# A two-layer graph attention kernel with its second layer in three staggered steps, and its first layer's sums in two halves

## Chip, core and metric

The kernel runs on one core of a Trainium2 chip. The metric is device time in microseconds (us) for one whole execution; lower is better. The core has TensorE (PE in the profile; PEld are its weight loads), VectorE (DVE), ScalarE (ACT), GpSimd (POOL) and SyncE (SP), each with a queue of its own, and they run at the same time, tied by semaphores that the kernel sets by hand. TensorE shows two clock levels, 1.2 and 2.4 GHz.

## What is computed

A graph of 50,000 nodes with 128 features each and 12,500 edges. Two blocks follow each other, each with a residual and a layer norm. Cut to what matters:

```python
def gat_layer(x, W, a, src, dst, n_nodes, concat):
    h = x @ W
    s_src = h @ a[:f];  s_dst = h @ a[f:]
    score = s_src[src] + s_dst[dst]
    edge_e = exp(-leaky_relu(score, 0.2))
    rowsum = segment_sum(edge_e, src)
    msg = segment_sum(edge_e[:, None] * h[dst], src)
    h_prime = msg / (rowsum[:, None] + 1e-16)
    return elu(h_prime) if concat else h_prime

# block 0: eight heads of 64 features (W1), concatenated, then one layer of 128 (W2)
x_ = concat([gat_layer(x, W1[i], a1[i], src, dst, N, True) for i in range(8)])
h = gat_layer(x_, W2, a2, src, dst, N, False)
h = where(deg == 0, x, h)
x = layernorm(x + elu(h))
# block 1: messages over the edges whose cosine similarity passes, then a two-layer network
agg = segment_sum(relu(x[src] + edge_attr) * mask, dst)
x = layernorm(x + relu(((1 + eps) * x + agg) @ W1 + b1) @ W2 + b2)
```

Everything is float32 outside the sorting and comparing of keys.

## The kernel before

The edges are sorted by source node first (counting matmuls and indirect writes, to about 285 us of the profiled execution). Then they lie in 125 partitions of 100 edges, and are worked off in 25 turns (TURNS = 25) of U = 4 columns, so one turn is 500 edges. Edges of one source are summed by a matmul with a 0/1 matrix: `same` tells which edges of this column have the same source, `carry` adds the running sum `agg` of the column before. The running sum makes the columns a chain: matmul pair into PSUM, copy to `agg` by ScalarE, next matmul pair.

**First attention layer** (lines 684 to 735 on GpSimd, 1010 to 1095 on VectorE, 1383 to 1470 on TensorE, 1645 to 1734 on ScalarE). GpSimd gathers the rows of x for both ends of each edge (L697). TensorE transposes them, makes the scores (L1394) and the 512 features of the eight heads (`heads`, L1400). ScalarE makes the weights of all four columns by one exponential per turn (`exp_scores`, L1654, into `esc`, 32 columns wide). VectorE multiplies features with weights (`message`, L1013, into `msg`). `add_up` on TensorE sums both: four calls of matmul, with 512 columns of messages into bank 6 (L1411, L1412) and with 8 columns of weights into bank 7 (the same two lines). A float32 matmul call appears in the trace as two instructions. `copy_agg` copies both banks (L1658, L1659). `mean` divides (L1019 to L1023), `elu` and a second projection follow (L1419, L1426), and GpSimd writes the result out (L707). Beside this, the layer norm of the nodes without edges runs in pieces, in chunks of 512 nodes: `a_sum_of` (L909, L911), statistics (L916), and `a_norm_of` on ScalarE (L1595).

**Second attention layer** (`get_g`, `put_x1` and `layer2` on GpSimd; `layer2` on VectorE, TensorE and ScalarE). GpSimd gathers four columns of projected rows (L744) and later scatters four columns of results (L754): eight indirect DMAs per turn. VectorE does, in this order and waiting in place: messages of this turn (L1142), the norm's bias of the turn before (L1137), the 0/1 matrices of the next turn (L1007, L1008), a wait for the four sums of this turn, the mean (L1149 to L1153), the scores of the next turn (L1129 to L1133), a wait for ScalarE's exponential, the residual sum (L1160, L1163), statistics and moments (L1167, L1172). `msg2` and `agg2` have one buffer each. TensorE does the keys of the next turn (L1376) and four pairs of matmuls (L1488, L1489), each of them waiting for ScalarE's copy of the pair before (L1753).

After it come the edge messages of block 1 (GpSimd at 12 indirect DMAs per turn, L795 and L809) and the network over all nodes. `pipelined` unrolls turns 0 and 1 and the last three, and loops over the rest.

Of the kernel before, what the change touches and what calls it, by code (L numbers as in the profile page):

```python
# [14 lines left out]
def build_gnn(nc, x, src, dst, edge_attr, W1g, a1g, W2g, a2g, W1m, b1m, W2m, b2m, epsm, out):  # L15
# [30 lines left out]
    with ctx:  # L46
# [177 lines left out]
        same_of = (same[:], msg[:, 0].rearrange("p (u e) -> p u e", u=U))  # L224
        carry_of = (carry[:], msg[:, 1].rearrange("p (u e) -> p u e", u=U))
# [52 lines left out]
        msg2 = sb("msg2", [P, U, D + 1])  # L278
        agg2 = sb("agg2", [P, U, D + 1])
# [331 lines left out]
        def _(pool):  # L611
# [162 lines left out]
            with pool.Fori(0, TURNS // 2 - 1) as pair:  # L774
                for half in range(2):
                    layer2(pair * 2 + (1 + half), 1 - half, None)
            layer2(TURNS - 2, 1, None)
            layer2(TURNS - 1, 0, None)
# [65 lines left out]
        def _(dve):  # L844
# [165 lines left out]
            def message(turn, j):  # L1010
                dve.wait_ge(esc_ready, turn + 1)
                dve.wait_ge(h_psum, turn * U + (j + 1))
                v.tensor_tensor(msg[:, j % 2].rearrange("p (h f) -> p h f", h=HEADS),  # L1013
                                pb[4 + j % 2][0:P, :].rearrange("p (h f) -> p h f", h=HEADS),
                                esc[:, j].unsqueeze(2).broadcast_to([P, HEADS, FH]), ALU.mult).then_inc(msg_ready, 1)

            def mean(turn, j):
                dve.wait_ge(agg_ready, turn * U + (j + 2))
                v.tensor_scalar(rsum[:, j], agg[:, j, HEADS * FH:], 1e-16, None, ALU.add).then_inc(rsum_step, 1)  # L1019
# [3 lines left out]
                v.tensor_tensor(hp[:, j % 2].rearrange("p (h f) -> p h f", h=HEADS),  # L1023
                                agg[:, j, 0:HEADS * FH].rearrange("p (h f) -> p h f", h=HEADS),
                                rsum[:, j].unsqueeze(2).broadcast_to([P, HEADS, FH]), ALU.mult).then_inc(hp_ready, 1)
# [113 lines left out]
            def layer2(turn, k, use):  # L1139
                dve.wait_ge(e2_ready, turn + 1)  # L1140
                for j in range(U):
                    last = v.tensor_scalar(msg2[:, j, 0:D], g[:, k, j, 0:D], msg2[:, j, D:D + 1], None, ALU.mult)  # L1142
                last.then_inc(msg_ready, 1)
                if not isinstance(turn, int) or turn > 0:
                    l2_bias_of(turn - 1, 1 - k)
                if not isinstance(turn, int) or turn < TURNS - 1:
                    same_keys(turn + 1, 1 - k, turn + (TURNS + 2))
                dve.wait_ge(agg_ready, (turn * U) + (T + U + 1))
                v.tensor_scalar(rs2[:, 0], agg2[:, :, D], 1e-16, None, ALU.add).then_inc(rsum_step, 1)  # L1149
# [3 lines left out]
                v.tensor_tensor(h2[:], agg2[:, :, 0:D], rs2[:, 1].unsqueeze(2).broadcast_to([P, U, D]),  # L1153
                                ALU.mult).then_inc(hp_ready, 1)
                if not isinstance(turn, int) or turn < TURNS - 1:
                    scores2_of(turn + 1, 1 - k, use + k)
# [17 lines left out]

            same_keys(0, 0, TURNS + 1)
            scores2_of(0, 0, 0)
            pipelined(dve, layer2)
            l2_bias_of(TURNS - 1, 0)

# [63 lines left out]
            def edge_messages(turn, k):  # L1243
# [4 lines left out]
                for j in range(U):  # L1248
                    last = v.tensor_scalar(msg2[:, j, 0:D], ea[:, k, j], 0.0, simt[:, 1, j:j + 1], ALU.max, ALU.mult)  # L1249
# [60 lines left out]
        def _(pe):  # L1310
# [92 lines left out]
            def add_up(turn, j):  # L1403
                if j == 0:
                    pe.wait_ge(same_ready, turn + 2)
                    pe.wait_ge(esc_ready, turn + 1)
# [73 lines left out]
            def layer2(turn, k, use):  # L1480
# [4 lines left out]
                for j in range(U):  # L1485
                    pe.wait_ge(agg_ready, turn * U + (T + j + 1))
                    o = pb[3][0:P, 0:D + 1]
                    te.matmul(o, same_of[k][:, j], msg2[:, j], start=True, stop=False)  # L1488
                    te.matmul(o, carry_of[k][:, j], agg2[:, (j - 1) % U], start=False, stop=True).then_inc(agg_psum, 1)  # L1489
# [14 lines left out]
            def edges(turn, k, use):  # L1504
# [6 lines left out]
                for j in range(U):  # L1511
                    for i in range(U):
                        last = te.matmul(pb[k][0:P, j * D:(j + 1) * D], same4[:, k, i, j * P:(j + 1) * P], msg2[:, i, 0:D],  # L1513
# [42 lines left out]
        def _(act):  # L1556
# [95 lines left out]
            def exp_scores(turn):  # L1652
                act.wait_ge(lr_ready, turn + 2)
                a.activation(esc[:], lr[:], ACT.Exp, scale=-1.0).then_inc(esc_ready, 1)  # L1654

            def copy_agg(turn, j):
                act.wait_ge(agg_psum, turn * U + (j + 1))
                a.copy(agg[:, j, 0:512], pb[6][0:P, :])  # L1658
                a.copy(agg[:, j, 512:], pb[7][0:P, 0:HEADS]).then_inc(agg_ready, 1)  # L1659
# [16 lines left out]
            def layer1_first(turn, k, use):  # L1676
# [4 lines left out]
                exp_scores(turn)  # L1681
                copy_agg(turn, 0)

            def layer1(turn, k, use):
# [17 lines left out]
                copy_agg(turn, 1)  # L1702
                copy_xx(turn, 0)
# [18 lines left out]
                if more:  # L1722
                    exp_scores(turn + 1)
# [137 lines left out]
```

## Time and profile before

| | us |
|---|---|
| median of 3 runs | 2145.08 |
| lowest and highest of them | 2142.27, 2147.43 |
| the profiled execution, whole | 2147.46 |
| its span in the profile | 2145.7 |
| first attention layer, about 400 to 945 | 545 |
| second attention layer, 956.7 to 1283.4 | 327 |
| edge messages of block 1, about 1284 to 1707 | 423 |
| network over the nodes, to the end | 438 |

Over the span PE is busy 68%, DVE 69%, ACT 51%, POOL 54%. These are averages over stages with different limits, so the stages are read apart: busy time of each engine in a stretch, then who waits for whom in it, then single turns in order of time.

### The profile page before, as it was taken

How to read it: one execution, taken by the hardware profiler on the slowest of the kernel's cores; microseconds unless marked ns; L12 is line 12 of the kernel's file. 1: busy time of each engine (PE TensorE's matmuls, PEld its weight loads, DVE VectorE, ACT ScalarE, POOL GpSimd, SP SyncE). 2: the span in 40 equal slices, each digit the busy share in tenths (PEclk: the TensorE clock that was granted, in tenths of full speed). 3: DMA queues.
4: the chain of work that ended last, by engine and by line, in shares of the span. 5: the costliest groups of instructions: out<-in, count | busy, mean ns of one | idle time of the engine just before them, and what ended most of it. 6: DMA issues, size and time to landing. Idle time of an engine off the chain costs nothing.

```text
span 2145.7 us, 35382 instructions
## 1 busy us (share of the span) xinstructions
PE 1449.9 (68%) x8172; PEld 1079.0 (50%) x8172; DVE 1484.4 (69%) x4938; ACT 1103.7 (51%) x2948; POOL 1150.1 (54%) x1076
## 2 busy tenths in 40 slices
PE   7566648888888888864444432443333359999998
PEld 3455425555555655543333322443333347777776
DVE  8999957777777777754554445555555538888887
ACT  0788826666666666642333321111111139999998
POOL 2566653555555554325666647777777743333332
PEclk9767869999999999985555556667666679999999
DMA  4587733333333333211111112333333345555653
GB/s 118 216 304 292 300 98 93 102 105 99 97 100 105 106 99 97 80 36 38 41 39 41 41 36 58 59 59 59 60 59 59 55 125 196 204 196 200 203 194 132
DMA packets 134719, 246.68 MB, mean 115 GB/s; under 512 B 33639, under 2 KB 47721, under 8 KB 131734
## 3 DMA queue, kind: packets, MB, share of 16 engines
q1 hardware_dynamic: 94678, 195.17, 26.4%
q0 software_dynamic: 40000, 51.04, 12.1%
q8 instruction: 15, 0.25, 0.1%
q14 instruction: 26, 0.21, 0.0%
HBM read 118.15 MB, written 123.17 MB: 112 GB/s over the span
## 4 chain that ended last, share of the span: by engine, by line
PE 43%; DVE 20%; issue 17%; POOL 8%; ACT 8%; DMA 2%; DVEq 1%; ACTq 0%; POOLq 0%; SPq 0%
PE pb L1539 8%; PE pb L1532 8%; POOL xs_room L795 4%; PE pb L1400 4%; PE pb L1488 4%; POOL agg_tab L809 4%; PE pb L1513 3%; PE pb L1426 3%; PE pb L1412 3%; PE pb L1411 3%; DVE a_stat L916 2%; PE pb L1489 2%; PE pb L1525 2%; ACT ar L1595 2%; DVE ar L909 2%
## 5 line engine op out<-in xcount | busy, mean ns | idle before, releaser
L697 POOL DMA_INDIRECT xin<-in_x_dram,slots_a x200 | 225.6, 1128 | 267.8 <-issue 240.6
L1513 PE MATMUL pb<-msg,same 128*128 128x128 f32 x800 | 152.6, 378 | 282.6 <-DVE msg L1249 251.0
L1513 PEld LDWEIGHTS pb<-msg,same 128*128 128x128 f32 x800 | 148.1, 290 | 286.8 <-issue 286.8
L795 POOL DMA_INDIRECT xs_room<-x_tab,slots_d x200 | 195.7, 978 | 63.0 <-issue 61.2
L1539 PE MATMUL pb<-w2m,hid_room 128*128 128x128 f32 x1568 | 191.2, 275 | 0.8 <-DVE ar L1285 0.8
L1532 PE MATMUL pb<-agg,w1m 128*128 128x512 f32 x392 | 188.2, 603 | 1.3 <-ACT agg L1800 1.3
L1539 PEld LDWEIGHTS pb<-w2m,hid_room 128*128 128x128 f32 x1568 | 182.9, 192 | 1.5 <-DVE ar L1285 1.0
L809 POOL DMA_INDIRECT agg_tab<-xs_room,e_rows x100 | 157.6, 1576 | 38.4 <-issue 29.9
L1788 ACT COPY xs_room<-pb 128x512 f32<-128x512 f32 x25 | 14.6, 585 | 310.1 <-PE pb L1513 296.6
L1426 PE MATMUL pb<-w2g,xx_t 128*128 128x130 f32 x800 | 118.0, 292 | 72.2 <-issue 61.8
L1595 ACT ACTIVATE ar<-ar,a_bias,a_rstd 128x128 f32<-128x128 f32 x392 | 160.8, 482 | 0.2 <-DVE a_bias L928 0.2
L1817 ACT ACTIVATE xin<-ar,post_bias,post_rstd 128x128 f32<-128x128 f32 x392 | 160.2, 479 | 0.0
L754 POOL DMA_INDIRECT x_tab<-x1s,slots_c x100 | 103.6, 1036 | 86.8 <-issue 71.3
L1426 PEld LDWEIGHTS pb<-w2g,xx_t 128*128 128x128 f32 x800 | 100.0, 195 | 97.7 <-issue 93.0
L1805 ACT ACTIVATE hid_room<-pb,b 128x512 f32<-128x512 f32 x196 | 134.4, 686 | 26.3 <-PE pb L1532 26.2
L666 POOL DMA_INDIRECT meta_tab<-row_stage,move_idx x100 | 101.5, 1015 | 80.6 <-DVE move_idx L961 57.7
L707 POOL DMA_INDIRECT g_tab<-g2s,slots_c x100 | 99.9, 999 | 82.9 <-ACT g2s L1674 50.4
L1412 PE MATMUL pb<-agg,carry 128*128 128x512 f32 (+1 forms) x400 | 136.8, 425 | 0.0
L838 POOL TENSOR_TENSOR ax<-ax,b 128x512 f32<-128x512 f32 x50 | 64.2, 1286 | 134.6 <-DVE agg L1272 134.6
L838 POOL TENSOR_TENSOR ae<-ae,b 128x512 f32<-128x512 f32 x48 | 60.9, 1269 | 130.3 <-DVE agg L1272 130.3
L744 POOL DMA_INDIRECT g<-g_tab,slots_b x100 | 96.6, 966 | 40.7 <-issue 34.1
L1400 PE MATMUL pb<-w1g,xt 128*128 128x512 f32 x200 | 117.3, 673 | 0.0
(230 smaller groups left out, 3889.8 us busy)
## 6 DMA issues: line engine op xcount, KB each, us to landing
g_tab<-same SPq DMA_DIRECT2D x23, 1105.0 KB, 4.3
agg_tab<-same SPq DMA_DIRECT2D x29, 872.0 KB, 6.1
ax<-in_x_dram SPq DMA_DIRECT2D x98, 256.0 KB, 3.4
x_tab<-ar SPq DMA_DIRECT2D x98, 256.0 KB, 2.1
ar<-agg_tab SPq DMA_DIRECT2D x98, 256.0 KB, 2.9
out_dram<-xin SPq DMA_DIRECT2D x98, 256.0 KB, 2.4
ax<-x_tab SPq DMA_DIRECT2D x50, 256.0 KB, 2.7
ae<-x_tab SPq DMA_DIRECT2D x48, 256.0 KB, 2.7
```

Of the source, the lines that this page charges most:

```text
L697: gp.indirect_dma_start(out=rows[:, k, j], out_offset=None, in_=x, in_offset=bass.IndirectOffsetOnAxis(ap=slots_a[:, k, j, c:c + 1], axis= ...
L795: gp.indirect_dma_start(out=rows[:, k, j], out_offset=None, in_=x1_tab, in_offset=bass.IndirectOffsetOnAxis(ap=slots_d[:, k, j, c:c + 1], ...
L809: gp.indirect_dma_start(out=agg_tab, out_offset=bass.IndirectOffsetOnAxis(ap=e_rows[:, k, j:j + 1], axis=0), in_=e_sum[:, k, j], in_offset ...
L1400: te.matmul(pb[4 + j % 2][0:P, :], xt[:, 1, j * P:(j + 1) * P], w1g[:].rearrange("d h f -> d (h f)"), start=True, stop=True).then_inc(h_ps ...
L1412: last = te.matmul(o, carry[:, j], b, start=False, stop=True)
L1426: last = te.matmul(pb[3][0:P, 0:D + 2], xx_t[:, c], w2g[:, c], start=(c == 0), stop=(c == C2 - 1))
L1513: last = te.matmul(pb[k][0:P, j * D:(j + 1) * D], same4[:, k, i, j * P:(j + 1) * P], msg2[:, i, 0:D], start=(i == 0), stop=(i == U - 1))
L1532: te.matmul(pb[5 + c][:, 0:G], w1m[:, c], hin_t, start=True, stop=True).then_inc(hid_psum, 1)
L1539: last = te.matmul(pb[7][0:P, j * D:(j + 1) * D], hid[:, k % 2, c, j * P:(j + 1) * P], w2m[:, c], start=(c == 0), stop=(c == 1))
L1595: last = a.activation(ar[:, w, i, j], ar[:, w, i, j], ACT.Identity, bias=a_bias[:, w, i, j:j + 1], scale=a_rstd[:, w, i, j:j + 1])
L1805: a.activation(hid[:, k % 2, c], pb[5 + c][:, 0:G], ACT.Relu, bias=b1[:, c:c + 1]).then_inc(hid_ready, 1)
L1817: last = a.activation(outb[:, k, j], post_sum[:, k, j], ACT.Identity, bias=post_bias[:, k, j:j + 1], scale=post_rstd[:, k, j:j + 1])
```

## The change

**Second layer.** `msg2` and `agg2` get two buffers each (`msg2` now lies in the room of `hot`, which only the sorting uses). VectorE's turn is cut into `messages2`, `mean2` and `sum2`, and its loop body takes them of different turns: scores of the next turn, mean of the turn before, bias of the turn two before, messages and 0/1 matrices of the next, residual sum of the turn before. ScalarE's body puts one piece between each two copies of sums, and norms the turn two before. GpSimd scatters the turn two before (`put_x1(turn - 2, k)`) where it scattered the turn before. TensorE's order stays; its carried sum is read from the other buffer at the first column.

**First layer.** The message tile is 520 columns wide: two halves of four heads, each with 256 features and their 4 weights. `add_up` makes four matmul calls of 260 columns in place of two of 512 and two of 8; `copy_agg` makes two copies of 260. `esc` is gone: ScalarE writes the weights into `msg`, whose two buffers alternate by column, so the exponential is made per column: four of 8 columns per turn, the third after the copy of column 0's sums, the fourth after that of column 1.

```diff
-        esc = sb("esc", [P, U, HEADS])
-        msg = sb("msg", [P, 2, HEADS * FH])
+        msg = sb("msg", [P, 2, HEADS * FH + HEADS])
...
-        msg2 = sb("msg2", [P, U, D + 1])
-        agg2 = sb("agg2", [P, U, D + 1])
+        msg2 = hot[:].rearrange("p w u f -> p (w u f)").bitcast(F32)[:, 0:2 * U * (D + 1)].rearrange("p (w u f) -> p w u f", w=2, u=U)
+        agg2 = sb("agg2", [P, 2, U, D + 1])
...
-                if not isinstance(turn, int) or turn >= 1:
-                    put_x1(turn - 1, 1 - k)
+                if not isinstance(turn, int) or turn >= 2:
+                    put_x1(turn - 2, k)
...
+            def layer2(turn, k, use):
+                more = not isinstance(turn, int) or turn < TURNS - 1
+                if more:
+                    scores2_of(turn + 1, 1 - k, use + k)
+                if not isinstance(turn, int) or turn > 0:
+                    mean2(turn - 1, 1 - k)
+                if not isinstance(turn, int) or turn > 1:
+                    l2_bias_of(turn - 2, k)
+                if more:
+                    messages2(turn + 1, 1 - k)
+                    same_keys(turn + 1, 1 - k, turn + (TURNS + 2))
+                if not isinstance(turn, int) or turn > 0:
+                    sum2(turn - 1, 1 - k)
...
-                a0 = agg[:, (j - 1) % U]
-                for o, m, b in ((pb[6][0:P, :], msg[:, j % 2], a0[:, 0:512]), (pb[7][0:P, 0:HEADS], esc[:, j], a0[:, 512:])):
-                    te.matmul(o, same[:, j], m, start=True, stop=False)
-                    last = te.matmul(o, carry[:, j], b, start=False, stop=True)
+                for side in range(2):
+                    o = pb[6 + side][0:P, 0:HALF]
+                    te.matmul(o, same[:, j], halves(msg[:, j % 2])[:, side], start=True, stop=False)
+                    last = te.matmul(o, carry[:, j], halves(agg[:, (j - 1) % U])[:, side], start=False, stop=True)
...
-            def exp_scores(turn):
-                act.wait_ge(lr_ready, turn + 2)
-                a.activation(esc[:], lr[:], ACT.Exp, scale=-1.0).then_inc(esc_ready, 1)
+            def exp_scores(turn, j):
+                if j == 0:
+                    act.wait_ge(lr_ready, turn + 2)
+                a.activation(weights(msg[:, j % 2]), lr[:, j].rearrange("p (s h) -> p s h", s=2), ACT.Exp, scale=-1.0).then_inc(esc_ready, 1)
...
+                copy_agg2(0)
+                if not isinstance(turn, int) or turn < TURNS - 1:
+                    exp_scores2(turn + 1, 1 - k)
+                copy_agg2(1)
                 if not isinstance(turn, int) or turn > 0:
-                    norm2(turn - 1, 1 - k)
+                    exp_h2(turn - 1)
+                copy_agg2(2)
+                if not isinstance(turn, int) or turn > 1:
+                    norm2(turn - 2, k)
+                copy_agg2(3)
+                if not isinstance(turn, int) or turn > 0:
+                    rstd2(turn - 1, 1 - k)
```

VectorE, one turn of the second layer's loop, before (`msg` is `msg2`, `rs` the reciprocal sums, `h` the mean, `sc` the scores, `l_` the layer norm's):

```order
487 L1142 TENSOR_SCALAR msg<-g,msg 128x128 x4
...
489 L1137 SCALAR_TENSOR_TENSOR l_b<-l_mom,l_rs 128x4
...
492 L1007 TENSOR_TENSOR msg<-pb,key_pad 128x512
...
496 L1149 TENSOR_SCALAR rs<-agg 128x4
...
499 L1153 TENSOR_TENSOR h<-agg,rs 128x512
...
502 L1129 TENSOR_TENSOR sc<-g,s_src 128x4
...
507 L1160 SCALAR_TENSOR_TENSOR x1s<-hex,xs_room 128x512
508 L1163 SCALAR_TENSOR_TENSOR x1s<-h,x1s 128x512
509 L1167 BN_STATS l_stat<-x1s 128x6 x4
```

And now (`hot` is the new place of `msg2`):

```order
506 L1145 TENSOR_TENSOR sc<-g,s_src 128x4
...
511 L1163 TENSOR_SCALAR rs<-agg 128x4
...
514 L1167 TENSOR_TENSOR h<-agg,rs 128x512
...
516 L1153 SCALAR_TENSOR_TENSOR l_b<-l_mom,l_rs 128x4
517 L1158 TENSOR_SCALAR hot<-g,hot 128x128 x4
...
520 L1023 TENSOR_TENSOR same<-pb,key_pad 128x512
...
524 L1174 SCALAR_TENSOR_TENSOR x1s<-hex,xs_room 128x512
525 L1177 SCALAR_TENSOR_TENSOR x1s<-h,x1s 128x512
526 L1181 BN_STATS l_stat<-x1s 128x6 x4
```

The messages of a turn now stand in the body before, behind the scores, and the mean stands ahead of them and belongs to the turn before. GpSimd's queue over the whole second layer, before (L744 gathers, L754 scatters):

```order
73 L744 DMA g<-g_tab,slots_b 128x130 x12
...
77 L744 DMA g<-g_tab,slots_b 128x130 x4
...
80 L754 DMA x_tab<-x1s,slots_c 50000x128 x4
...
89 L754 DMA x_tab<-x1s,slots_c 50000x128 x12
```

And now:

```order
73 L758 DMA g<-g_tab,slots_b 128x130 x16
...
77 L758 DMA g<-g_tab,slots_b 128x130 x4
...
80 L768 DMA x_tab<-x1s,slots_c 50000x128 x4
...
88 L758 DMA g<-g_tab,slots_b 128x130 x4
89 L768 DMA x_tab<-x1s,slots_c 50000x128 x20
```

Four more gathers stand ahead of the first scatter, and five turns' scatters in place of three stand behind the last gather. TensorE in the first layer, one `add_up` before and then one now:

```order
79 L1411 MATMUL pb<-msg,same 128x512
80 L1412 MATMUL pb<-agg,carry 128x512
81 L1411 MATMUL pb<-esc,same 128x8
82 L1412 MATMUL pb<-agg,carry 128x8
```

```order
79 L1442 MATMUL pb<-msg,same 128x260
80 L1443 MATMUL pb<-agg,carry 128x260
81 L1442 MATMUL pb<-msg,same 128x260
82 L1443 MATMUL pb<-agg,carry 128x260
```

The number of matmuls stays; their widths are evened out.

## Rows read from the trace of the kernel before

**Rows 1.** Stretches: busy us of PE, PEld, DVE, ACT, POOL; PEclk; DMA share, GB/s.

```profile
600.00:700.00 100.00, 86.73 (x470) 58.84 (x470) 77.10 (x233) 61.95 (x180) 52.35 (x48) 0.97 0.34 103
966.00:1270.00 304.00, 141.27 (x581) 111.30 (x580) 150.87 (x554) 96.15 (x338) 184.99 (x185) 0.50 0.16 38
```

**Rows 2.** Waits, second layer: us in total, times, longest us.

```profile
DVE rs L1149 <- ACT agg L1753: 127.6, 25, 6.3
```

**Rows 3.** GpSimd, one turn of the second layer, in order of time: start, us.

```profile
1110.29 1.17 POOL L754 DMA_INDIRECT x_tab<-x1s,slots_c  x1 [2.04 <-issue]
...
1115.64 0.99 POOL L744 DMA_INDIRECT g<-g_tab,slots_b  x1 [0.30 <-issue]
...
1122.90 1.17 POOL L754 DMA_INDIRECT x_tab<-x1s,slots_c  x1 [2.48 <-issue]
```

**Rows 4.** VectorE beside it, in order of time: start, us.

```profile
1112.83 0.89 DVE L1142 TENSOR_SCALAR msg<-g,msg 128x128 f32<-128x128 f32 x4
...
1122.47 0.69 DVE L1160 SCALAR_TENSOR_TENSOR x1s<-hex,xs_room 128x512 f32<-128x512 f32 x1 [0.66 <-ACT hex L1757]
```

**Rows 5.** Chain of waits, a pair of the second layer's turns: start, us.

```profile
1100.38 0.85 DVE msg L1142 x4
...
1101.28 0.80 PE pb L1488 x2
...
1102.54 0.28 ACT agg L1753
...
1107.46 0.10 ACT slots_c L1642
1107.56 1.64 ACT x1s L1745 x4
...
1125.25 0.85 DVE msg L1142 x4
```

**Rows 6.** Second layer's start, in order of time.

```profile
960.53 0.96 POOL L744 DMA_INDIRECT g<-g_tab,slots_b  x1 [0.30 <-issue]
...
963.07 0.18 DVE L1129 TENSOR_TENSOR sc<-g,s_src 128x4 f32<-128x4 f32 x1 [6.24 <-DMA g<-g_tab,slots_b]
```

**Rows 7.** Its first scatter, in order of time.

```profile
986.26 1.06 POOL L754 DMA_INDIRECT x_tab<-x1s,slots_c  x1 [1.82 <-issue]
```

**Rows 8.** Its last scatters, in order of time.

```profile
1277.38 0.98 POOL L754 DMA_INDIRECT x_tab<-x1s,slots_c  x1 [0.93 <-ACT x1s L1745]
```

**Rows 9.** Its last landing, in the chain of waits.

```profile
1281.24 2.12 DMA x_tab<-x1s,slots_c
```

**Rows 10.** Chain of waits, two turns of the first layer: start, us.

```profile
588.91 2.36 issue
...
593.70 0.86 PE pb L1411 x2
...
595.76 1.00 PE pb L1426 x8
...
613.76 2.36 issue
...
617.25 1.62 PE pb L1400 x2
...
640.30 2.36 issue
```

**Rows 11.** Chain of waits over the whole first layer, 20 such rows.

```profile
408.18 2.36 issue
...
897.44 2.36 issue
```

**Rows 12.** GpSimd and VectorE in the first layer, in order of time.

```profile
605.78 1.42 POOL L697 DMA_INDIRECT xin<-in_x_dram,slots_a  x1 [8.15 <-issue]
...
607.45 0.69 DVE L1023 TENSOR_TENSOR hid_room<-agg,rsum 128x512 f32<-128x512 f32 x1
607.50 1.49 POOL L697 DMA_INDIRECT xin<-in_x_dram,slots_a  x1 [0.30 <-issue]
```

More of the change, by code:

```diff
@@ L769, in layer2 @@
                     get_g(turn + 2, k)
-                if not isinstance(turn, int) or turn >= 1:
-                    put_x1(turn - 1, 1 - k)
+                if not isinstance(turn, int) or turn >= 2:
+                    put_x1(turn - 2, k)
             layer2(0, 0, 0)
[L774 to L778, printed above, removed]
+            layer2(1, 1, 0)
+            with pool.Fori(1, TURNS // 2 - 1) as pair:
+                for k in range(2):
+                    layer2(pair * 2 + k, k, None)
+            for turn in range(TURNS - 3, TURNS):
+                layer2(turn, turn % 2, None)
+            put_x1(TURNS - 2, 1)
             put_x1(TURNS - 1, 0)
@@ L1137, in l2_bias_of, with messages2, mean2 @@
                 v.scalar_tensor_tensor(l2_b[:, w], l2_mom[:, w, :, 0], -1.0, l2_rs[:, w], ALU.mult, ALU.mult).then_inc(ln_bias_ready, 1)
-            def layer2(turn, k, use):
+            def messages2(turn, k):
                 dve.wait_ge(e2_ready, turn + 1)
                 for j in range(U):
-                    last = v.tensor_scalar(msg2[:, j, 0:D], g[:, k, j, 0:D], msg2[:, j, D:D + 1], None, ALU.mult)
+                    last = v.tensor_scalar(msg2[:, k, j, 0:D], g[:, k, j, 0:D], msg2[:, k, j, D:D + 1], None, ALU.mult)
                 last.then_inc(msg_ready, 1)
[L1144 to L1147, printed above, removed]
+            def mean2(turn, k):
                 dve.wait_ge(agg_ready, (turn * U) + (T + U + 1))
-                v.tensor_scalar(rs2[:, 0], agg2[:, :, D], 1e-16, None, ALU.add).then_inc(rsum_step, 1)
+                v.tensor_scalar(rs2[:, 0], agg2[:, k, :, D], 1e-16, None, ALU.add).then_inc(rsum_step, 1)
                 dve.wait_ge(rsum_step, turn + T + 1)
@@ L1152, in layer2, with sum2 @@
                 dve.wait_ge(rsum_ready, turn + T + 1)
-                v.tensor_tensor(h2[:], agg2[:, :, 0:D], rs2[:, 1].unsqueeze(2).broadcast_to([P, U, D]),
+                v.tensor_tensor(h2[:], agg2[:, k, :, 0:D], rs2[:, 1].unsqueeze(2).broadcast_to([P, U, D]),
                                 ALU.mult).then_inc(hp_ready, 1)
-                if not isinstance(turn, int) or turn < TURNS - 1:
-                    scores2_of(turn + 1, 1 - k, use + k)
+            def sum2(turn, k):
                 dve.wait_ge(l2_exp, turn + 1)
@@ L1248, in edge_messages @@
                 for j in range(U):
[L1249 removed]
+                    last = v.tensor_scalar(msg2[:, 0, j, 0:D], ea[:, k, j], 0.0, simt[:, 1, j:j + 1], ALU.max, ALU.mult)
                 last.then_inc(emsg_ready, 1)
@@ L1680, in layer1_first @@
                 a_rstd_of(chunk_of(0, 2) + 1, TURNS + 1, 0, slice(0, 3))
-                exp_scores(turn)
+                exp_scores(turn, 0)
+                exp_scores(turn, 1)
                 copy_agg(turn, 0)
+                exp_scores(turn, 2)
             def layer1(turn, k, use):
@@ L1702, in layer1 @@
                 copy_agg(turn, 1)
+                exp_scores(turn, 3)
                 copy_xx(turn, 0)
@@ L1722, in layer1 @@
                 if more:
-                    exp_scores(turn + 1)
+                    exp_scores(turn + 1, 0)
+                    exp_scores(turn + 1, 1)
                 norms(2)
@@ L1730, in layer1 @@
                     copy_agg(turn + 1, 0)
+                    exp_scores(turn + 1, 2)
                 copy_g2(turn, 3, w)
```

62 lines of the change are left out of this document (39 added, 23 removed).

## The prediction

> **What bounds the kernel now.** I read the busy time by stretch first, then who waits for whom, then the chain of waits, then single turns. Line numbers are those of the kernel before.
>
> In the second attention layer nothing is full: of 304 us VectorE is busy 151, TensorE 141, ScalarE 96, GpSimd 185, and the granted clock is 0.50, the 1.2 GHz level [rows 1]. A pair of turns takes 24.87 us (the messages at 1100.38 and at 1125.25), so a turn takes 12.43 [rows 5], and 304 / 12.43 gives 24.5 turns. The turn is a circle: messages, four pairs of matmuls with a copy behind each (1101.28 to the copy's end at 1102.82, 1.54, and 0.04 to the next), mean, exponential, residual sum, statistics, and only then the next messages, as all of VectorE's part stands in one queue. VectorE waits 127.6 us in 25 waits for the sums [rows 2], 5.1 a turn. GpSimd has eight indirect DMAs in each turn. From scatter to scatter it took 12.61 us, of which 2.48 was idle ahead of the last one, where 0.30 is what stands ahead of each DMA anyway [rows 3]. So it really waited 2.18, and its own work is 12.61 - 2.18 = 10.43 us a turn.
>
> In the first layer TensorE is busy 86.7% and VectorE 77% of a stretch of 100 us, at a granted clock of 0.97 [rows 1]. Twenty places of 2.36 us stand in its chain, one a turn: TensorE there waits for ScalarE, which normalizes a chunk and copies, once the scores are ready. From the first at 408.18 to the last at 897.44 [rows 11] is 489.26 us over 19 turns, 25.75 a turn. They come in two lengths: 24.85 (588.91 to 613.76) and 26.54 (613.76 to 640.30) [rows 10]. In the long one a pair of 512 columns takes 1.62 (617.25) where one takes 0.86 (593.70): a stretch at 1.2 GHz behind the idle time, which costs 1.69. By the sum of lengths, 10 of the 19 turns are long.
>
> **The second layer, part by part.** Nothing is removed. Work per turn in steady state, engine by engine, if nobody waits for the circle:
> - VectorE: 150.87 / 24.5 = 6.2 us busy [rows 1], with gaps some 7.2. Its wait of 5.1 goes, since it now takes the mean of the turn before, whose sums were copied during its last body.
> - TensorE with ScalarE: four pairs at 1.58 are 6.3. TensorE's busy 5.8 a turn less 4 x 1.24 leaves 0.8 for the key matmuls. ScalarE's pieces now lie between the copies. Three of them hide in the 1.3 us that a pair of matmuls takes; the norm with its indices is 1.74 [rows 5] and sticks out by 0.4. Sum 7.5. The clock stays at 1.2 GHz in this sum; at 2.4 it would be less, and it is not the bound.
> - GpSimd: 10.43. This becomes the bound.
>
> The gathers' condition, messages of turn t before gather t+2, is now met a whole body early. The scatter of turn t-2 waits for the norm of t-2, which follows that turn's moments by one body. Landing of a gather: last issue ends 961.49, scores start 963.07, so 1.58 [rows 6]. From there to the norm's end in that body are scores 0.6, mean 1.1, bias 0.15, the third copy and 1.74 of norm, about 5 us, while GpSimd wants the result some 9 us after that landing (4.05 left of its period behind the landing, then 5.1 of gathers). So 4 us of slack: the forecast rests on this.
>
> What comes in its way is GpSimd meeting VectorE. A first scatter beside the residual sum takes 1.17 [rows 3, 4] against 0.98 for a later one [rows 8]; a gather of the first layer takes 1.42, and 1.49 beside an operation with both inputs in SBUF (607.45) [rows 12], against 0.96 to 0.99 for those of the second layer [rows 3, 6]. So far the mean falls where GpSimd stood idle or nearly so. Added per turn: nothing, if the lengthening stays the one scatter already in 10.43, up to 0.8 (0.47 and 0.5, less the 0.19 in it). I take 0.2, nearest to the second layer's own rows: 10.63 a turn.
>
> The start: the first scatter came at 986.26 [rows 7]. Now five gathers stand ahead of it, which GpSimd alone would finish at 956.7 + 20 x 1.27 = 982.1 (the first at 956.7, three issues of 1.28 ahead of 960.53 [rows 6]), but the result of turn 0 is normed two bodies later. I take 987, between 982 and 992. Then 20 full periods to the scatter of turn 20: 987 + 20 x 10.63 = 1199.6. Behind the last gather only scatters are left, four more turns, each between 5.35 (GpSimd alone, 1110.29 to 1115.64 [rows 3]) and 7.5 (the sums' chain): 21.4 to 30; I take 26. The last turn's scatters then begin at 1225.6, where they began at 1277.38 [rows 8]: **-51.8 us**. The last landing, 2.12 behind the last issue [rows 9], opens the next stage as before, so all of it reaches the end. Of the buffers: the new room for messages costs no instruction.
>
> **The first layer, part by part.** One `add_up` fills TensorE from 593.70 to 595.76, 2.06 us, of which its 512-column instructions are 4 x 0.43 = 1.72, 0.84 ns a column, and the 8-column ones 0.34 [rows 10]. Eight (four calls of two) of 260 columns take 8 x 0.218 = 1.75 by the column; with the 0.016 that a 130-column instruction has over its columns (1.00 / 8 less 0.109, 595.76) 1.88. I take 1.76: wide instructions show no such excess. So -0.30, between -0.18 and -0.31.
>
> Only the first of a turn's four lies on the path: between 2.36 us and the mean that VectorE waits for. Behind it VectorE runs nearly without a gap to the next scores, and TensorE's three other gains end in its waits. Where a copy of the sums is 512 and 8 wide it is now 260 and 260, the same columns, nothing. Of the exponentials, the third and fourth stand behind copies where ScalarE waits for TensorE next; the first two replace one inside the 2.36 us. A small operation takes 0.10 of the queue (L1642 [rows 5]), so +0.07, at most +0.10. VectorE's multiply keeps its 512 columns. Messages of column 2 now wait for the copy of column 0's sums, but the bias ahead of them waits for a later ScalarE step already. Per turn -0.30 + 0.07 = -0.23, over 24 turns **-5.5 us**, bounds -2 and -6.
>
> The clock: TensorE's idle place stays, and its place in time shifts. I leave 10 of 19 turns long. None long would be 10/19 x 24 x 1.69 = -21; all long, 9/19 x 24 x 1.69 = +19.
>
> **The sum.** 2147.46 (profiled execution, whole) - 51.8 - 5.5 = 2090.2. That execution lies 2.4 above the median of the runs, so the runs' median should be 2087.8, say **2088 us**.
>
> **Rivals.**
> 1. The clock in the first layer. More of TensorE's time is idle in each turn, and the place of that idle time moves, so all turns could be long: 2088 + 19 = 2107. Or none: 2067. For it: the lengths now alternate, so small shifts decide. Against: the idle place itself keeps its 2.4 us.
> 2. The second layer stays bound by a circle, now over two turns: scatter, landing, free buffer, residual sum, moments, bias in the next body, norm, scatter. Its own parts are 5.35 + 1.2 + 3.0 + 0.6 + 1.8 and up to a body of 7.2 for its place in the queues: 19.2, under 20.9. If each body also waits some 2 us, a turn takes 11.7 in place of 10.63: 20 x 1.1 = +22, 2110.
> 3. VectorE and GpSimd shut each other out. A turn has four VectorE pieces that could: mean 0.69, two residual sums of 0.69, messages 0.89 [rows 4], together 2.96. If GpSimd stands still for each, its turn is 10.43 + 2.96 less the 0.19 in it, 13.2; 20 turns give back 51, the last four some 2: 2141, no change that can be told. Against: the scatters beside the residual sum grew by 0.19 and not by 1.4.
> 4. Slower. GpSimd now works all the time beside VectorE, and every DMA could take what the gather at 607.50 took, 1.49 + 0.30 = 1.79, a turn 14.3: 20 x 3.7 = +74, 2162. It decides from 10.63 + 57/20 = 13.5 a turn on, 0.36 more for every DMA. Only some of the first layer's gathers are so long.
>
> The Trainium skill ("SBUF — State Buffer", section "SBUF: two separate sides") speaks for rival 3: a port pair is shared, and it is "an exclusive lock, not a bandwidth split"; it names VectorE operations with two SBUF inputs against a GpSimd operation that reads SBUF. By that rule as it stands the time would be rival 3's; 1.49 beside the operation at 607.45 agrees that it exists, 1.17 at 1122.90 that it takes less than the whole operation.
>
> **Chances.** Forecast 0.70. Rival 1: all long 0.08, none long 0.07. Rival 2: 0.08. Rival 3: 0.03. Rival 4: 0.04. Range: bounds of the forecast are 10.43 to 11.23 a turn (-4 to +12), the start and tail (-10 to +9), the first layer (-1 to +3), and part of the clock's -21 and +19, not all at one end: 2062 to 2112, which takes in rivals 1 and 2. A measurement of this kernel can tell about 0.2%, 4.3 us. Faster by more: 0.70 + 0.08 + 0.07 + 0.08 = 0.93. Within: 0.03. Slower: 0.04.
>
> **What would show it.** In the profile after: GpSimd in the middle of the second layer back to back, with 0.30 ahead of each DMA and no 2 us idle; a scatter period near 10.6; VectorE's wait for the sums gone; the first scatter near 987 and the last turn's near 1220. In the first layer `add_up` at 1.76 us and the 2.36 us place near 2.43; the number of turns near 26.3 and near 24.6. Wrong would be: a wait of GpSimd for normed rows in each turn (rival 2), DMAs of 1.2 to 1.5 us throughout (3, 4), or all first-layer turns of one length (1).

## The result

The changed kernel takes **2093.45 us** (median of 4 runs, 2088.55 to 2095.68) where the kernel before took 2146.26 beside it (4 runs, 2142.27 to 2147.56): ratio 0.9761, 95% interval 0.9749 to 0.9774. The forecast was 2088, range 2062 to 2112. The medians of the kernel before differ a little from one comparison to the next (2142.84 to 2146.26), so the experiments are read by their ratios.

The profiled execution's span fell from 2145.7 to 2092.5, by 53.2 us. Four marks on GpSimd divide it: the first gather of the second layer, its first scatter, the scatter 20 turns later, and the first scatter of the last turn.

| us | before | after | difference | forecast |
|---|---|---|---|---|
| first gather of the second layer | 956.70 | 942.10 | -14.6 | -5.5 |
| from there to the first scatter | 29.56 | 30.47 | +0.9 | +0.7 |
| 20 turns from that scatter | 248.4 | 224.6 | -23.8 | -35.8 |
| from there to the last turn's scatters | 42.75 | 28.71 | -14.0 | -16.8 |
| all behind them, to the end of the span | 868.3 | 866.6 | -1.7 | 0 |

The second layer gave 36.9 where 51.8 were forecast, the first layer and what lies ahead of the second 14.6 where 5.5 were.

The busy time by stretch, columns as in [rows 1], of the kernel after:

```profile
600.00:700.00 100.00, 85.25 (x484) 65.58 (x483) 79.45 (x239) 65.68 (x199) 50.20 (x49) 0.95 0.33 105
1000.00:1200.00 200.00, 105.70 (x427) 80.36 (x425) 113.98 (x402) 65.86 (x245) 156.41 (x144) 0.50 0.17 44
```

In the second layer GpSimd is now busy 78% (185 of 304 before), and 144 DMAs times the 0.30 that stand ahead of each are another 43 us: 156 + 43 is the whole stretch. TensorE stays at the 1.2 GHz level, granted clock 0.50, and this costs nothing as long as GpSimd sets the pace.

The waits of the second layer, 970 to 1200, kernel after (us in total, times, longest):

```profile
DVE sc L1145 <- DMA g<-g_tab,slots_b: 56.5, 20, 3.1
...
DVE x1s L1174 <- SPq L557: 28.0, 20, 1.4
POOL x_tab L768 <- issue: 25.3, 83, 0.3
POOL g L758 <- issue: 24.7, 81, 0.3
```

VectorE's wait for the sums [rows 2] is gone. VectorE now waits twice a turn, 2.8 us on average for a gather's landing and 1.4 us for SyncE's word that a buffer of sums has been scattered. Both are waits for GpSimd's own DMAs. GpSimd never waits for more than 0.3.

One turn of GpSimd, kernel after, in order of time (start, us, idle ahead), against [rows 3]:

```profile
995.10 1.03 POOL L768 DMA_INDIRECT x_tab<-x1s,slots_c  x1 [0.30 <-issue]
996.44 1.00 POOL L768 DMA_INDIRECT x_tab<-x1s,slots_c  x1 [0.30 <-issue]
997.75 1.48 POOL L768 DMA_INDIRECT x_tab<-x1s,slots_c  x1 [0.31 <-issue]
999.53 0.98 POOL L768 DMA_INDIRECT x_tab<-x1s,slots_c  x1 [0.30 <-issue]
1000.82 0.99 POOL L758 DMA_INDIRECT g<-g_tab,slots_b  x1 [0.30 <-issue]
1002.12 1.42 POOL L758 DMA_INDIRECT g<-g_tab,slots_b  x1 [0.30 <-issue]
1003.84 0.95 POOL L758 DMA_INDIRECT g<-g_tab,slots_b  x1 [0.30 <-issue]
1005.10 0.96 POOL L758 DMA_INDIRECT g<-g_tab,slots_b  x1 [0.30 <-issue]
1006.36 1.03 POOL L768 DMA_INDIRECT x_tab<-x1s,slots_c  x1 [0.31 <-issue]
```

Back to back, 11.26 us; the mean over 20 turns is 11.23. Five of the eight DMAs take what they took before, and the first scatter takes 1.03 for 1.17. The third scatter and the second gather take 1.48 and 1.42, and so in nearly every turn. What VectorE does at these two moments, kernel after, one turn later, all engines in order of time:

```profile
1008.73 0.18 DVE L1165 RECIPROCAL rs<-rs 128x4 f32<-128x4 f32 x1
1008.94 0.69 DVE L1167 TENSOR_TENSOR h<-agg,rs 128x512 f32<-128x512 f32 x1
1009.00 1.48 POOL L768 DMA_INDIRECT x_tab<-x1s,slots_c  x1 [0.30 <-issue]
...
1013.26 0.69 DVE L1174 SCALAR_TENSOR_TENSOR x1s<-hex,xs_room 128x512 f32<-128x512 f32 x1 [1.41 <-SPq L557]
1013.37 1.42 POOL L758 DMA_INDIRECT g<-g_tab,slots_b  x1 [0.30 <-issue]
1013.99 0.69 DVE L1177 SCALAR_TENSOR_TENSOR x1s<-h,x1s 128x512 f32<-128x512 f32 x1
```

The mean (L1167) and the first half of the residual sum (L1174), both with two inputs in SBUF, are each some 0.1 us under way when a DMA starts. The two DMAs are longer by 0.50 and 0.45. Less the 0.14 of the first scatter, this is the 0.8 a turn that the forecast had as its bound and not as its value.

The end of the second layer, GpSimd of the kernel after, where the forecast had 26 us for four turns:

```profile
1197.16 1.03 POOL L768 DMA_INDIRECT x_tab<-x1s,slots_c  x1 [0.31 <-issue]
...
1205.20 1.00 POOL L768 DMA_INDIRECT x_tab<-x1s,slots_c  x1 [2.63 <-ACT x1s L1784]
...
1213.29 0.98 POOL L768 DMA_INDIRECT x_tab<-x1s,slots_c  x1 [3.22 <-ACT x1s L1784]
...
1218.56 0.98 POOL L768 DMA_INDIRECT x_tab<-x1s,slots_c  x1 [0.43 <-issue]
...
1225.87 0.98 POOL L768 DMA_INDIRECT x_tab<-x1s,slots_c  x1 [2.24 <-ACT x1s L1784]
```

That is 28.7 us: GpSimd waits for normed rows ahead of three of the four last turns, 2.63, 3.22 and 2.24.

In the first layer, the chain of waits of the kernel after, around the place that took 2.36 [rows 10]:

```profile
556.25 2.44 issue
...
580.71 2.44 issue
```

One turn from 556.25 to 580.71: 24.46 where a short one took 24.85. And `add_up` on TensorE, kernel after, in order of time:

```profile
591.04 0.60 PE L1442 MATMUL pb<-msg,same 128*128 128x260 f32 x2
591.48 0.60 PE L1443 MATMUL pb<-agg,carry 128*128 128x260 f32 x2
591.92 0.60 PE L1442 MATMUL pb<-msg,same 128*128 128x260 f32 x2
592.36 0.60 PE L1443 MATMUL pb<-agg,carry 128*128 128x260 f32 x2
592.80 1.02 PE L1432 MATMUL pb<-w1g,xt 128*128 128x512 f32 x2
593.66 0.60 PE L1450 MATMUL pb<-ident,hid_room 128*128 128x128 f32 x4
```

Durations overlap, since matmuls are pipelined, so the starts are read: 591.04 to 592.80 is 1.76 us, as forecast, and 0.22 for each instruction of 260 columns is still 0.84 ns a column. The pair behind (L1432) takes 0.86.

### The profile page after: what moved, and what is told of

It is laid out like the page before. It is cut to its first block, busy times and chain, and to the rows that moved or that the text cites. A ratio compares the mean times of both kernels' runs of the same rounds, so it can differ in the third digit from the quotient of the medians.

```text
span 2092.5 us, 35467 instructions
## 1 busy us (share of the span) xinstructions
PE 1422.8 (68%) x8172; PEld 1108.1 (53%) x8172; DVE 1489.5 (71%) x4938; ACT 1105.8 (53%) x3023; POOL 1151.3 (55%) x1076
## 4 chain that ended last, share of the span: by engine, by line
PE 36%; issue 20%; DVE 19%; POOL 14%; ACT 6%; DMA 3%; DVEq 1%; POOLq 0%; ACTq 0%; SPq 0%
PE pb L1571 8%; PE pb L1564 8%; POOL x_tab L768 4%; PE pb L1545 4%; POOL xs_room L811 4%; PE pb L1432 3%; POOL agg_tab L825 3%; DVE a_stat L932 3%; PE pb L1457 3%; PE pb L1557 2%; POOL g L758 2%; DVE ar L925 2%; PE pb L1450 2%; ACT ar L1627 1%; PE pb L1442 1%
## 5 line engine op out<-in xcount | busy, mean ns | idle before, releaser
L711 POOL DMA_INDIRECT xin<-in_x_dram,slots_a x200 | 208.7, 1044 | 268.9 <-issue 232.0
L1545 PE MATMUL pb<-hot,same 128*128 128x128 f32 x800 | 151.4, 376 | 284.9 <-DVE hot L1281 252.9
L1545 PEld LDWEIGHTS pb<-hot,same 128*128 128x128 f32 x800 | 146.9, 288 | 289.1 <-issue 289.1
L1457 PE MATMUL pb<-w2g,xx_t 128*128 128x130 f32 x800 | 113.3, 285 | 62.1 <-issue 51.8
L768 POOL DMA_INDIRECT x_tab<-x1s,slots_c x100 | 110.0, 1100 | 37.8 <-issue 29.7
L1442 PE MATMUL pb<-msg,same 128*128 128x260 f32 x400 | 127.0, 400 | 0.0
L758 POOL DMA_INDIRECT g<-g_tab,slots_b x100 | 106.4, 1064 | 36.6 <-issue 33.0
L1443 PE MATMUL pb<-agg,carry 128*128 128x260 f32 x400 | 122.9, 389 | 0.0
```

The lines of the kernel that those rows point to most:

```text
L711: gp.indirect_dma_start(out=rows[:, k, j], out_offset=None, in_=x, in_offset=bass.IndirectOffsetOnAxis(ap=slots_a[:, k, j, c:c + 1], axis= ...
L758: gp.indirect_dma_start(out=g[:, k, j], out_offset=None, in_=g2_tab, in_offset=bass.IndirectOffsetOnAxis(ap=slots_b[:, k, j:j + 1], axis=0 ...
L768: gp.indirect_dma_start(out=x1_tab, out_offset=bass.IndirectOffsetOnAxis(ap=slots_c[:, w, j:j + 1], axis=0), in_=x1s[:, w, j], in_offset=N ...
L1442: te.matmul(o, same[:, j], halves(msg[:, j % 2])[:, side], start=True, stop=False)
L1457: last = te.matmul(pb[3][0:P, 0:D + 2], xx_t[:, c], w2g[:, c], start=(c == 0), stop=(c == C2 - 1))
```

## The experiments

The theory after the result: the second layer's period is GpSimd's own work, 10.3, plus two hold-ups of 0.5 by VectorE's operations with two inputs in SBUF; the first layer gained by `add_up`'s shorter instructions and by something that goes with its turn's length. The rivals: the long DMAs belong to the traffic and not to VectorE; a circle through two turns sets the period and GpSimd only seems full; the two parts of the change help or hurt each other.

**One part alone.** The first layer's hunks of the change, on the kernel before:

```diff
-                for o, m, b in ((pb[6][0:P, :], msg[:, j % 2], a0[:, 0:512]), (pb[7][0:P, 0:HEADS], esc[:, j], a0[:, 512:])):
+                for side in range(2):
+                    o = pb[6 + side][0:P, 0:HALF]
...
```

> The kernel before with the first layer's change alone (two halves of 260 columns, weights written into the message tile). Theory: the change took 14.6 us ahead of the second layer (start of its first gather 956.70 before, 942.10 after), so this kernel runs 14 to 16 us faster than before, ratio 0.993: lengths of the first layer's turns 24.46 and 26.14 where they were 24.85 and 26.54, and some 9 long ones in place of 13. Rival: the prediction's -5.5, if the fewer long turns come from elsewhere, 0.9975.

Measured: ratio 0.9917 (0.9904 to 0.9931). Turns take 24.45 or 26.14, and 9 of 24 are long ones, as expected. The second layer's period is 12.42, as before, and its first gather comes at 940.21, 16.5 earlier.

The second layer's hunks alone:

```diff
-                if not isinstance(turn, int) or turn >= 1:
-                    put_x1(turn - 1, 1 - k)
+                if not isinstance(turn, int) or turn >= 2:
+                    put_x1(turn - 2, k)
...
+            def messages2(turn, k):
...
```

> The kernel before with the second layer's stagger alone. Theory: the stage shrinks from 320.7 (first gather to last turn's first scatter) to 283.8, -37 us, ratio 0.983, with GpSimd back to back at a period of 11.26; the first layer's turns stay 24.85 and 26.54. Rival (the two parts need each other, or the first layer's change moved something in the second stage): less than -30 or more than -45.

Measured: ratio 0.983 (0.9817 to 0.9844), period 11.22, and from the first gather to the last turn's scatters 283.5 us where it was 320.7. The two gains, 0.83% and 1.70%, make 2.53% against 2.39% for both: the parts add up, but for 3 us that lie inside the intervals. The first layer's part is a real gain of 18 us and not a side effect of the second's.

**Whose are the long DMAs?** First the small operands of the mean into PSUM; nothing else moves:

```diff
-        rs2 = sb("rs2", [P, 2, U])
+        rs_ps = pb[6][0:P, 0:2 * U].rearrange("p (w u) -> p w u", w=2)
```

> The changed kernel with the second layer's reciprocal sums kept in a PSUM bank, so that the mean's multiply has one input in SBUF. Theory (VectorE with two inputs in SBUF holds up an indirect DMA of GpSimd): the third scatter falls from 1.48 to 1.0 us, the period from 11.26 to 10.8, and the time by about 20 x 0.47 = 9.5 us against the changed kernel (2084). Rival (the long scatter comes from its place in the queue or from the table writes): no change, 2093.

Then also the mean's result and its exponential, so that each of the three large operations, the mean and the two halves of the residual sum, has at most one input in SBUF:

```diff
-        h2 = sb("h2", [P, U, D])
-        hex2 = sb("hex2", [P, U, D])
+        h2 = pb[5][0:P, :].rearrange("p (u d) -> p u d", u=U)
+        hex2 = pb[4][0:P, :].rearrange("p (u d) -> p u d", u=U)
```

> The changed kernel with reciprocal sums, mean and its exponential in PSUM banks, so that mean and both residual sums have one input in SBUF each. Theory: both long DMAs of a turn (1.48 and 1.42) fall to about 1.0, the period from 11.26 to 10.3 to 10.4, 20 x 0.9 = 18 us off the changed kernel: about 2075, which would beat both. VectorE and ScalarE may take some 0.05 more for PSUM, off the bound. Rival: GpSimd's DMAs stay as long, 2093; or the residual sum's operations alone matter, then half.

Measured: 2082.28, ratio 0.9715 (0.9702 to 0.9728), period 10.75; and 2070.75, ratio **0.9657** (0.9638 to 0.9676), period 10.30. GpSimd with the mean's operands moved, in order of time:

```profile
1034.91 0.98 POOL L768 DMA_INDIRECT x_tab<-x1s,slots_c  x1 [0.30 <-issue]
...
1038.78 1.42 POOL L758 DMA_INDIRECT g<-g_tab,slots_b  x1 [0.30 <-issue]
```

The third scatter is short again, the second gather is not. With all three moved, the same place and VectorE beside it:

```profile
1041.17 0.98 POOL L768 DMA_INDIRECT x_tab<-x1s,slots_c  x1 [0.30 <-issue]
...
1045.04 0.97 POOL L758 DMA_INDIRECT g<-g_tab,slots_b  x1 [0.30 <-issue]
```

```profile
1040.91 0.70 DVE L1167 TENSOR_TENSOR pb<-agg,pb 128x512 f32<-128x512 f32 x1
...
1044.94 0.69 DVE L1174 SCALAR_TENSOR_TENSOR x1s<-pb,xs_room 128x512 f32<-128x512 f32 x1 [1.22 <-SPq L557]
```

VectorE's operations take the same 0.7 and still overlap the starts of the two DMAs. In the first of these kernels only the reciprocal sums moved to PSUM, and with them one input of the mean; in the second the mean and its exponential moved too. So the hold-ups are VectorE's second SBUF input, one for each operation, and no traffic. GpSimd is still back to back at 10.30. This kernel beats both: 22 us below the changed one by the two ratios, of which 19.5 lie in the second layer (264.3 from its first gather to the last turn's scatters, for 283.8).

**Is GpSimd full, and was it not before?** One gather more in each turn, into spare room (with a wait that this room is free), first in the kernel before:

```diff
+                gp.indirect_dma_start(
+                    out=spare[:, k], out_offset=None, in_=g2_tab,
+                    in_offset=bass.IndirectOffsetOnAxis(ap=slots_b[:, k, 0:1], axis=0)).then_inc(moved[k], 16)
```

> The kernel before with one more indirect gather per turn of the second layer (row of column 0 again, into a tile that nothing reads): 1.26 us more for GpSimd per turn. Theory: GpSimd waits 2.18 of 12.43 us there, so the gather hides; the turn stays 12.43, at most +3 us in all at the start and end, ratio 1.000 to 1.002. Rival: GpSimd is on the circle already, +31 us.

and then the same lines in the changed kernel:

> The changed kernel with the same additional gather per turn of the second layer. Theory: GpSimd is the bound, so each of some 21 turns with gathers is 1.26 longer, period 11.23 to 12.5, +25 to +30 us against the changed kernel, about 2120. Rival: the bound is the circle over two turns (landing, free buffer, residual sum, norm), then a part of it hides: under +15.

Measured: before, ratio 1.0012 (1.0003 to 1.0021), period 12.42, unchanged; after, ratio 0.9911 (0.9897 to 0.9925), period 12.48 where it was 11.23, and the layer longer by 29.2 us. GpSimd of the kernel before with the extra gather:

```profile
1035.10 1.17 POOL L761 DMA_INDIRECT x_tab<-x1s,slots_c  x1 [0.74 <-issue]
...
1040.46 0.99 POOL L747 DMA_INDIRECT xt<-g_tab,slots_b  x1 [0.30 <-issue]
```

It takes its 1.3 us out of the idle 2.04 to 2.48 of [rows 3]. In the changed kernel there is nothing to take it from: 24 such gathers lie behind the layer's first, at 1.27 each 30.5, and 29.2 of that is paid. The bound has moved to GpSimd.

**How much room has the circle?** VectorE repeats the statistics of the sums three times, 12 small operations, 2.40 us a turn, and in a second kernel six times, 4.72 us, all of it between the residual sum and the moments that the norm waits for:

```diff
+                for rep in range(3):
+                    for j in range(U):
+                        last = v.bn_stats(xt[:, 0, (rep * U + j) * 6:(rep * U + j + 1) * 6], u[:, j])
```

> The changed kernel with three further sets of four batch statistics per turn of the second layer, written where nothing reads them: about 2.5 us more for VectorE per turn, between residual sum and moments, one input each. Theory (GpSimd is the bound, VectorE has slack; it now waits 3.06 for the gather and 1.41 for the free buffer in a turn): the period stays 11.23, at most +3 us in all from the tail's turns, 2093 to 2097. Rival (the circle over two turns sits just under GpSimd's period): period above 12, +20 us or more.

> The same with six further sets, about 5.0 to 5.2 us more for VectorE per turn. VectorE's own work is 11.23 less 4.47 of waits, 6.76 a turn; with 5.1 more it is 11.9 and becomes the bound: period 11.8 to 12.2, +12 to +20 us over the stage and some 5 in the tail, about 2112. If its waits can't all be used (part of them is latency of the copies and the norm), the period is longer, 12.5 to 13.

Measured: 2094.55, ratio 0.9771 (0.9755 to 0.9787), period 11.21; and 2108.38, ratio 0.9835 (0.9818 to 0.9851), period 11.38. With 2.40 more the middle of the layer doesn't notice, and VectorE's wait for the gather falls from 2.8 to 0.6. With 4.72 more both of VectorE's waits on GpSimd are gone, and VectorE itself is full, 190.5 of 200 us (columns as in [rows 1], six repeats):

```profile
1000.00:1200.00 200.00, 96.94 (x422) 79.97 (x423) 190.53 (x823) 67.74 (x251) 141.38 (x141) 0.56 0.16 44
```

GpSimd now waits once a turn. It waits not for normed rows but for ScalarE's copy of the gather's indices (L1821), which stands behind a step that needs VectorE's moments. GpSimd and VectorE, six repeats, in order of time:

```profile
1037.08 1.02 POOL L758 DMA_INDIRECT g<-g_tab,slots_b  x1 [1.36 <-ACT slots_b L1821]
1038.40 0.97 POOL L758 DMA_INDIRECT g<-g_tab,slots_b  x1 [0.30 <-issue]
1039.68 1.10 POOL L758 DMA_INDIRECT g<-g_tab,slots_b  x1 [0.30 <-issue]
```

```profile
1039.27 0.68 DVE L1174 SCALAR_TENSOR_TENSOR x1s<-hex,xs_room 128x512 f32<-128x512 f32 x1
```

The period is 11.38, under the 11.8 to 12.2 expected: VectorE's 6.76 and 4.72 more are 11.48, where 5.1 more had been reckoned with. GpSimd's own turn became shorter. VectorE's two operations are still under way when a gather starts, but with only 0.15 to 0.27 us left (1039.95 less 1039.68). In the layer's middle the means of gathers and scatters fall to 1.02 and 1.00 from 1.08 and 1.12, GpSimd's own turn to about 10.5, and its wait beyond the usual 0.30 is 0.9 on average. The tail alone, where GpSimd waits for VectorE's chain, grew by 4.6 and by 10.6.

**The first layer's 0.40 a turn.** The narrow pair of `add_up` ahead of the wide one, in the kernel before:

```diff
-                for o, m, b in ((pb[6][0:P, :], msg[:, j % 2], a0[:, 0:512]), (pb[7][0:P, 0:HEADS], esc[:, j], a0[:, 512:])):
+                for o, m, b in ((pb[7][0:P, 0:HEADS], esc[:, j], a0[:, 512:]), (pb[6][0:P, :], msg[:, j % 2], a0[:, 0:512])):
```

> The kernel before with one line changed: in add_up the two narrow matmul calls (8 columns) come first and the two of 512 columns last. The same work. Theory: an instruction behind a narrow one pays for its own weight load, which a wide one would hide (behind the narrow pair the projection's eight took 0.98 to 1.00 us, behind a 260-column one 0.90; the 512-column pair 0.94 against 0.86), so the two that follow add_up get 0.08 shorter and the turns of the first layer 24.77 and 26.46, some 2 us in all; the 512-column pair behind the narrow ones gives part of that back. Rival: the width of the follower's own columns sets it, no change at all: turns of 24.85 and 26.54.

Measured: ratio 1.0002 (0.9992 to 1.0013), turns of 24.86 and 26.53 as before. TensorE, narrow first, in order of time:

```profile
622.71 1.06 PE L1426 MATMUL pb<-w2g,xx_t 128*128 128x130 f32 x8
623.60 1.02 PE L1400 MATMUL pb<-w1g,xt 128*128 128x512 f32 x2
...
624.90 0.29 PE L1411 MATMUL pb<-esc,same 128*128 128x8 f32 x2
625.04 0.37 PE L1412 MATMUL pb<-agg,carry 128*128 128x8 f32 x2
625.27 1.10 PE L1411 MATMUL pb<-msg,same 128*128 128x512 f32 x2
626.21 1.02 PE L1412 MATMUL pb<-agg,carry 128*128 128x512 f32 x2
627.07 1.02 PE L1400 MATMUL pb<-w1g,xt 128*128 128x512 f32 x2
```

The eight instructions of L1426, which took 1.00 behind the narrow pair [rows 10], take 0.89 (622.71 to 623.60) behind a wide one; by the starts alone it is 0.97 and 0.89. `add_up` itself takes 2.17 for 2.08 by the starts (597.89 to 599.97 in the kernel before): 0.94 of it is the first wide pair, 625.27 to 626.21, where the second takes 0.86. So both groups that were measured behind `add_up`'s 8-column instructions take some 0.08 more there. Moving the narrow pair moves that; only the change, which has none, removes it.

**The first layer's clock.** Four tiny copies of ScalarE more inside the place of 2.44, in the changed kernel, so that a turn is longer; nothing else is edited:

```diff
+                    for _j in range(4):
+                        a.copy(found[:, _j], ones[0:P, 0:2])
```

> The changed kernel with four added ScalarE copies of 2 columns per turn of the first layer, behind the two exponentials, on the path. Theory: they add 0.05 to 0.10 each, so turns are 24.7 to 24.86 and 26.4 to 26.5 long, and the number of long turns goes back from 9 of 24 towards 13, because only the length of a turn decides where TensorE's idle place falls against its clock: +5 to +10 us by length and +4 to +7 by clock, 2103 to 2110. Rival: the number of long turns hangs on something else in the new order of matmuls, and stays 9: then only the lengths, 2098 to 2103.

Measured: 2113.19, ratio 0.9859 (0.9835 to 0.9883), more than the copies and above the 2103 to 2110 expected. The short turns grew from 24.46 to 24.82, which over 24 is 8.7 us. The first layer grew by 18.6. The other 10 are long turns. By the starts of TensorE's scores, 15 of 24 turns are long where the changed kernel had 10, and six of the 15 take 27.2 to 27.3, 2.5 above the short ones in place of 1.68. The kernel before had 14. The other traces with the same first layers show 12 to 14 long turns at 24.85 (three) and 8 or 9 at 24.46 (six), so 15 is no chance of one execution. The share of turns in which TensorE spends a stretch at 1.2 GHz behind its idle place thus moved with four tiny copies. That it was the turn's length and nothing else that they shift is argued and not shown. The granted clock of 600 to 700 is 0.90 in this row (columns as in [rows 1]) against 0.95 after, but before it was 0.97 with a long turn every other time, so a single stretch of four turns doesn't settle it:

```profile
600.00:700.00 100.00, 84.53 (x455) 64.93 (x455) 74.06 (x224) 62.17 (x198) 49.73 (x48) 0.90 0.34 102
```

## Why the forecast came out as it did

- **The mechanism of the second layer was right.** GpSimd is the bound, VectorE's wait for the sums is gone, TensorE at half clock is not missed. The extra gather shows both sides, hidden before and paid nearly in full after.
- **The start's number was right, its reason was not.** 30.5 us from the first gather to the first scatter, 30.3 in the forecast. Twenty gathers at 1.27 are 25.4; GpSimd waited 4.3 beyond the usual 0.30 in three places, and three DMAs were 1.0 longer. The forecast had the first scatter wait for the normed rows of turn 0. In fact the waits stand ahead of gathers, two of them for ScalarE's copy of their indices, and the scatter follows the last gather at once (kernel after, GpSimd):

```profile
958.53 0.95 POOL L758 DMA_INDIRECT g<-g_tab,slots_b  x1 [1.59 <-ACT slots_b L1818]
...
972.57 1.03 POOL L768 DMA_INDIRECT x_tab<-x1s,slots_c  x1 [0.30 <-issue]
```

- **The step that failed is the added contention, 0.2 us a turn.** It is 0.8: period 11.23 for 10.63, over 20 turns 12.0 of the 14.9 us that the second layer fell short. I took 0.2 as "nearest to the second layer's own rows", a scatter that grew by 0.19 at 1122.90 [rows 3]. But VectorE's operation there ran from 1122.47 to 1123.16 [rows 4], so when the DMA began only 0.26 of it was left. Against the 1.03 that a turn's first scatter takes in the kernel after, where it meets nothing, it grew by 0.14. I read a partial overlap as the price of a full one. The full price stood in [rows 12], 1.49 for a DMA that began 0.05 after VectorE's operation, and I had it as the end of the range only.
- **Why in every turn.** The forecast had no place in the turn for the meetings. They have one: VectorE's mean follows the landing of the last gather (waits, 2.8 us), its residual sum follows the landing of the last scatter (1.4 us), so both stand at a fixed distance behind GpSimd's own issues and hit the same two DMAs each time. When the engine that is the bound wakes the other, the two keep a fixed distance.
- **The tail: 28.7 for 26**, inside its 21.4 to 30; 2.7 us of the shortfall. GpSimd waited for normed rows three times. It hangs on VectorE's chain and not on GpSimd, as the repeats of the statistics show.
- **The slack of about 4 us was there, and a little more.** In the kernel after, ScalarE has normed a turn's rows at 1012.12, and GpSimd is free for their scatter at 1017.31, so 5.2 us are to spare:

```profile
1010.47 1.65 ACT L1784 ACTIVATE x1s<-x1s,l_b,l_rs 128x128 f32<-128x128 f32 x4
...
1017.61 1.02 POOL L768 DMA_INDIRECT x_tab<-x1s,slots_c  x1 [0.30 <-issue]
```

2.40 us more of VectorE cost nothing in the period. 4.72 more made GpSimd wait, but by VectorE's own full queue and the copy of the indices, a path that the forecast didn't have. So rival 2's circle of 19.2 was not measured.
- **The first layer: -14.6 for -5.5, outside the bounds of -2 to -6.** `add_up` is 1.76 and the place of 2.36 is 2.44, both as forecast. Two things were missing. The group behind `add_up` also lost 0.08 or more: 2.06 + 1.00 [rows 10] became 1.76 + 0.90, and 2.08 + 0.94 became 1.76 + 0.86, about -0.40 a turn in place of -0.30. A turn measured 24.46 for 24.85. I had priced the narrow instructions by their own time. Of the -0.39 in a turn, -0.40 and +0.08 explain all but 0.07, which I didn't trace. Over 24 turns it is -9.4. The other 5 are long turns, 14 of 24 before and 10 after; the forecast left them where they were and had the clock as a rival of its own. This one trace is at the low end: the second layer's first DMA comes at 953.9 to 957.3 in the four traces with the old first layer, and at 935.7 to 942.1 in the seven with the new one.
- **The two misses of opposite sign** are why 2093.45 lies only 5 above 2088: 57.3 forecast, 9.1 more from the first layer, 14.9 less from the second, 1.7 behind it, is 53.2. That the total came so near is luck.
- **The rivals.** Rival 1 (all or no turns long): neither; 10 of 24, and the kernel with four more copies shows that the share does move. Rival 2: GpSimd waits for nothing in the middle of the layer, so not at this load. Rival 4 (every DMA 1.49): two in eight are. Rival 3 (VectorE and GpSimd shut each other out, 13.2 a turn): the mechanism is real, and I dismissed it for a wrong reason. The Trainium skill ("SBUF — State Buffer", section "SBUF: two separate sides") has a VectorE operation with two SBUF inputs hold the shared ports whole against a GpSimd operation that reads SBUF. Here a DMA that starts during such an operation ends 0.84 to 0.91 after the operation ends: 1009.63 and 1010.48, 1013.95 and 1014.79, and for the row that misled me 1123.16 and 1124.07. With that half of the rule the trace agrees. By the same rule whichever starts first has the ports for its whole length, so a DMA would block a VectorE operation too, and that shows nowhere: the second half of the residual sum begins 0.62 after the gather (1013.99), and it takes 0.69 in each of 21 turns. What made 13.2 too much is that only the operation under way at a DMA's start holds it up. The messages have one tensor as input, and the DMA that starts during them in the kernel before (1113.07, operation at 1112.83 [rows 4]) takes 0.98, and 1.07 a turn before. So of the four pieces that the rival added in full, two count, at 0.5 each.

## What to carry to other kernels

Price contention by the offset of the two instructions in the row, not by the row's duration: a DMA that grew by 0.19 had met the last 0.26 us of an operation. When a change makes one engine the bound and the other engine wakes on its landings, assume that they meet at the same place in every turn, and look at what can be taken out of the meeting; here three operands in PSUM were worth 22 us more, nearly half as much as the change. And in a loop whose engine drops to its lower clock behind an idle place, a small edit can change how many turns pay for it: here four copies moved it from 10 to 15 of 24.

## What was not expected of the hardware

- An indirect DMA's issue on GpSimd is held up by a VectorE operation with two SBUF inputs if that is under way when it starts, by what is left of it less some 0.13 us (0.63 left: 1.48 for 0.98; 0.58 left: 1.42 for 0.97; 0.27 left: 1.10 for 0.95), and not by one that starts 0.6 us later. With one of the two inputs in PSUM there is none (0.98 and 0.97), at the same 0.7 us for VectorE.
- Behind `add_up`'s instructions of 8 columns TensorE took some 0.08 to 0.11 us more for the next group: 0.94 for two of 512 columns where the next two took 0.86, and 1.00 for eight of 130 where they took 0.89 behind wide ones.
- The number of first-layer turns with a stretch at 1.2 GHz was 12 to 14 of 24 at a turn of 24.85 (four traces), 8 to 10 at 24.46 (seven traces), and 15 at 24.82 with the same instructions but four. The first and the last have nearly the same length and nearly the same count; what decides it in the chip no run here shows.
